# Loading the adjacency matrix of a four-layer graph kernel in one transfer instead of four

### What does this kernel compute?

```python
h = jnp.maximum(_layernorm(x, axis=-1), 0.0)
# first layer, n = 512
A_norm = A + jnp.eye(n)
deg = jnp.sum(A_norm, axis=0) + jnp.sum(A_norm, axis=1) - jnp.diagonal(A_norm)
dinv = jax.lax.rsqrt(deg)
A_hat = A_norm * dinv[:, None] * dinv[None, :]
agg = jnp.einsum('nm,bmd->bnd', A_hat, features)
h = jax.nn.relu(_batchnorm(x @ W1.T + b1, g1, be1))    # x = agg, over all graphs
out = _batchnorm(h @ W2.T + b2, g2, be2)
```

### Which lines change?

The four transfers of `adj` become one transfer with 8 KB a partition on SyncE's queue, and all that waited for a row tile waits for it. `x` of the first graph goes onto ScalarE's queue, ahead of the small vectors. VectorE's first instructions change order: the statistics of the first graph stand ahead of the row sums.

```diff
-        s_A = [sem(f"adj_rows_loaded_{t}") for t in range(NT)]
+        s_A = [sem("adj_loaded")]
...
-            for t in range(NT):
-                sp.dma_start(As[:, t], d["adj"][:, t]).then_inc(s_A[t], 16)
-                if t == 0:
-                    load_x(0)
+            sp.dma_start(As[:], d["adj"]).then_inc(s_A[0], 16)
             load_x(1)
             load_x(2)
...
-                pool.wait_ge(s_A[t], 16)
+                pool.wait_ge(s_A[0], 16)
...
-                pe.wait_ge(s_A[t], 16)
+                pe.wait_ge(s_A[0], 16)
...
         def _(act):
+            act.dma_start(X[:, 0], d["x"][:, 0]).then_inc(s_xl[0], 16)
             act.dma_start(vec[:], d["vectors"]).then_inc(s_vec, 16)
...
-                dve.wait_ge(s_A[t], 16)
+                dve.wait_ge(s_A[0], 16)
...
+            stats_of(0, 0).then_inc(s_mv, 1)
+            aggregated(0)
             row_sum(0)
-            stats_of(0, 0).then_inc(s_mv, 1)
             row_sum(1)
-            aggregated(0)
+            ln_rstd(0)
             row_sum(2)
-            ln_rstd(0)
             row_sum(3)
```

### Where does the old version spend its time?

One profiled execution on the slowest core, in us unless ns is written; L12 is line 12 of the kernel. 1 busy time (PEld: TensorE's weight loads), 2 busy tenths in 40 slices (PEclk: granted clock), 3 DMA queues, 4 the chain that ended last, 5 costly groups with the idle time before them and its releaser, 6 DMA issues.

```text
span 295.2 us, 3964 instructions; the slowest of 8 cores (292.6 to 295.2 us)
## 1 busy us (share of the span) xinstructions
PE 278.2 (94%) x1362; PEld 224.4 (76%) x1362; DVE 202.5 (69%) x529; ACT 168.4 (57%) x332; POOL 142.4 (48%) x166
## 2 busy tenths in 40 slices
PE   6699998999998799999999989889999999999996
PEld 6688886888873345688878676677889898888896
DVE  1588889899589978774656498975758857514412
ACT  2476997779855999267338545455836125423430
POOL 1438759978823467924988989900006401000000
PEclk9999999999999999999999999999999999999999
DMA  6998000000140000000030000003000000000002
GB/s 105 332 340 299 7 0 3 0 1 0 51 200 1 0 0 1 2 0 0 2 129 13 0 3 0 0 3 124 1 2 0 0 2 0 0 2 0 0 0 73
DMA packets 4196, 12.54 MB, mean 42 GB/s; under 512 B 592, under 2 KB 2000, under 8 KB 3280
## 3 DMA queue, kind: packets, MB, share of 16 engines
q1 hardware_dynamic: 4032, 12.26, 12.7%
q10 hardware_dynamic: 144, 0.02, 0.1%
HBM read 11.76 MB, written 0.52 MB: 42 GB/s over the span
## 4 chain that ended last, share of the span: by engine, by line
PE 74%; DVE 15%; ACT 5%; issue 3%; DMA 2%; POOL 1%; POOLq 0%; DVEq 0%; ACTq 0%
PE bank L56 18%; PE bank L58 17%; PE bank L57 17%; PE bank L958 6%; PE bank L1340 3%; PE bank L1934 2%; PE bank L485 2%; DMA H<-adj_dram 2%; DVE HN_lo L1474 1%; DVE p_diag L1089 1%; DVE WqT_lo L1763 1%; DVE lstm_cell L1437 1%; DVE bank L1435 1%; ACT lstm_gate_g L1383 1%; PE bank L1298 1%
## 5 line engine op out<-in xcount | busy, mean ns | idle before, releaser
L56 PE MATMUL bank<-AhT_hi,HN_hi 128*128 128x512 f32 x64 | 25.3, 396 | 1.5 <-POOL HN_lo L399 1.1
L579 ACT ACTIVATE XN<-x_rest,shift,rstd 128x128 f32<-128x128 f32 x56 | 23.1, 487 | 5.7 <-DVE shift L664 5.7
L57 PE MATMUL bank<-AhT_lo,HN_hi 128*128 128x512 f32 x64 | 24.9, 390 | 0.0
L1024 ACT ACTIVATE Y<-H,bn_shift,bn_scale 128x512 f32<-128x512 f32 x32 | 23.6, 806 | 2.3 <-PE bank L958 1.2
L58 PE MATMUL bank<-AhT_hi,HN_lo 128*128 128x512 f32 x64 | 24.9, 390 | 0.0
L958 PE MATMUL bank<-Y,W2T 128*128 128x512 f32 x48 | 21.8, 596 | 1.1 <-ACT Y L1024 1.1
L1383 ACT ACTIVATE bank<-bank,lstm_bias 128x256 f32<-128x256 f32 (+2 forms) x28 | 15.0, 537 | 12.7 <-PE bank L1340 9.6
L610 ACT ACTIVATE H<-bank,vec 128x512 f32<-128x512 f32 x32 | 21.1, 684 | 0.8 <-PE bank L58 0.3
L399 POOL TENSOR_TENSOR HN_lo<-XN,HN_hi 128x512 fp32r<-128x512 f32 (+1 forms) x14 | 17.8, 1268 | 6.7 <-DVE HN_hi L718 6.7
L711 DVE BATCH_NORM_STATS2 st<-H 128x6 f32<-128x512 f32 x30 | 18.8, 679 | 0.2
L958 PEld LDWEIGHTS bank<-Y,W2T 128*128 128x128 f32 x48 | 8.9, 190 | 11.6 <-issue 7.2
(11 more groups left out here) (351 smaller groups left out, 883.3 us busy)
## 6 DMA issues: line engine op xcount, KB each, us to landing
x_rest<-x_dram SPq DMA_DIRECT2D x3, 1024.0 KB, 12.8
H<-adj_dram SPq DMA_DIRECT2D x4, 256.0 KB, 8.1
AT_raw<-adjT_dram SPq DMA_DIRECT2D x1, 1024.0 KB, 17.6
P_raw<-adj_dram SPq DMA_DIRECT2D x1, 1024.0 KB, 19.9
WihT<-L_WihT_dram SPq DMA_DIRECT2D x1, 1024.0 KB, 5.5
WqT_raw<-adjT_dram SPq DMA_DIRECT2D x1, 1024.0 KB, 5.4
WhhT<-L_WhhT_dram SPq DMA_DIRECT2D x1, 768.0 KB, 7.0
X<-x_dram SPq DMA_DIRECT2D x2, 256.0 KB, 7.0
```

The lines of the kernel that those rows point to most:

```text
L56: nc.tensor.matmul(out, w[0], m[0], start=first, stop=False)
L57: nc.tensor.matmul(out, w[0], m[1], start=False, stop=False)
L579: last = nc.scalar.activation(XN[s][:, t], xin(2 * q + s)[:, t], ACT.Relu, bias=shift[:, s, t:t + 1], scale=rstd[:, s, t:t + 1])
L1024: nc.scalar.activation(Y1[b % 4][:, h], H1[:, h, b], ACT.Relu, bias=bn_shift[:, h:h + 1], scale=bn_scale[:, h:h + 1]).then_inc(s_y, 1)
```

### How long did it take before?

| | before |
|---|---|
| time, median of 3 | 297.98 us |
| profiled execution, its time / its span | 297.02 us / 295.2 us |
| busy share of TensorE / VectorE / ScalarE / GpSimd | 94% / 69% / 57% / 48% |
| chain that ended last, share of TensorE | 74% |

### What was predicted before the run?

The start of the first aggregation was taken as bound by adj's load and the column sums: landing at 7.1 us against an even point of 7.9 ends them some 0.8 us earlier, giving 297.2 us, within 295.6 and 299.0.

### Faster or slower?

Change in run time: +1.4%.

The changed kernel takes 302.11 us (median of 4 runs, 301.55 to 302.19) against 298.05 us before: 1.0137 times as long, 95% interval 1.0112 to 1.0163, or some 4.1 us more. It is slower, and most of the loss arises in the first 24 us. The profiled execution after took 302.19 us, with a span of 300.4 us on its slowest core (core 5); the granted clock (0.99 instead of 1.00) and the busy shares over the whole span hardly differ (TensorE 93% instead of 94%).

What follows compares the result with a forecast made beforehand.

Steps and rivals of the forecast that it cites:

- the strongest way to the other side: First load: low rate whatever the row size; adj and x land near 9.3 us, column sums end 1.4 us later, 299.4 us.
- ScalarE waited 2.22 us for the degrees, which absorbs it: ScalarE before the first aggregation: vectors behind x delay table loads and first normalization; its 2.22 us wait covers that.
- The landing of adj: Start of the kernel: the one transfer, 6.3 us plus up to 0.8 us for x beside it, lands at 7.1 us.
- the rows of 2 KB made the old load slow: Load of adj: four 2 KB transfers moved only 147 GB/s late in the load; 8 KB rows later run at 340.
- The column sums: Behind the load of adj: all 32 instructions take 7.3 us plus some 0.5 for the diagonal, ending 0.8 us earlier.
- The rest passes it on: Behind the first aggregation's start: mostly TensorE's chain, which should pass on the gain of some 0.8 us.

### Why was the prediction wrong?

The prediction gave 297.2 us, a small gain, with 299.4 us as the strongest way to the other side. The kernel took 302.11 us.

**The main cause.** ScalarE's queue now carries 256 KB of x and behind it the 24 KB of vectors, and the vectors land at 9.2 to 12.3 us instead of 5.0 to 6.9. ScalarE's first instruction waits for them; two table loads of 1.28 us follow, then the square root that the normalization of the first graph needs, and VectorE stands still for that root ahead of its last two row sums. So the degrees come at 18.25 us on the slowest core although the column sums are done at 15.57. With the wait for the vectors taken out and every transfer left where the change put it, the kernel took 299.25 us: 1.0035 times before instead of 1.0137, some 3.0 of the 4.1 us. That run takes out the late landing and the table loads behind it together; their shares are not separated. Nor is it the whole loss on every core: averaged over the 8 cores of the profiled executions, the first aggregation started at 18.1 us before, at 21.9 after and at 20.1 without the wait, so on the average core the late adj keeps some 2 us. But the time is that of the slowest core, and on the latest core these starts were 20.17, 23.81 and 21.10 us.

**The step that failed: "ScalarE waited 2.22 us for the degrees, which absorbs it".** The prediction saw that the vectors would stand behind x, and took ScalarE's idle time at one place as the price it could bear, without summing the new delay. On the slowest core the vectors came 6.6 us later than on the slowest before (5.68 to 12.26 us), three times that idle time. Two ways lead from there to the scaling of the rows. On ScalarE the normalization of the first graph, which its program has ahead of the root of the degrees, ended at 17.57 us, 1.7 us after the start of that root before (15.89). The prediction looked at this engine alone. On VectorE, by the changed order, the last two row sums, and so the degrees themselves, stand behind ScalarE's root for the first graph; the root of the degrees started at 18.52 us. That order was in the diff and in no term of the sum.

The Trainium skill, "ScalarE: Activation LUTs", section "What ACT_TABLE_LOAD costs", gives about 1283 ns for each such load whatever the set. By that the trace agrees: 1.28 us each, before and after; only their place in the chain is new.

**The landing of adj was mis-sized.** The prediction took 6.3 us from a 1 MB load in mid-kernel, plus 0.8 for x: 7.1. It was first used at 7.45 to 9.94 us over the cores; 9.1 us from issue to landing on the slowest. The early load ran at 214 to 258 GB/s beside x and other loads, not at the 340 that the prediction used: by 9.94 us this core had moved 1.78 MB, of which adj and that x are 1.31 MB. That the rows of 2 KB made the old load slow was read from one microsecond (147 GB/s, 7 to 8 us); in the next two the kernel before moved 318 and 408 GB/s, while three of its four transfers with such rows were still open. The load in mid-kernel was not a lone one either, as 768 KB were issued 0.37 us behind it, though another one with none behind it took 5.4 us, about the same. The prediction named a late adj, near 9.3 us, as its rival, and adj was that late; the reason given for it, that all cores start loading at once, no run here tests. And its price alone is small: with one transfer of adj and nothing else the kernel took 298.93 us, ratio 1.0023 (1.0001 to 1.0045), some 0.7 us where the rival had 1.4.

**The column sums were mis-sized too, the other way.** The prediction gave 7.3 us to the 32 instructions, at the rate of the slowest core before. On the slowest core after they took 5.2 us (10.38 to 15.57), and so ended no later than before on its slowest core. So a late adj by itself need not show there. The sum also stood on the core whose second tile came latest: it was used at 9.77 us there and at 6.69 to 8.76 us on the other seven. Averaged over the 8 cores the column sums ended at 13.4 us before and at 15.1 after.

**"The rest passes it on" was right in kind, with the sign turned.** The first aggregation started 3.64 us later on the latest core (20.17 to 23.81 us), and what follows took about as long as before: 276.0 to 276.8 us on the cores after, 275.0 to 276.8 before. The slowest core before had the shortest such rest (275.0), the slowest after 276.6, which is why the two profiled executions lie 5.2 us apart.

**Not foreseen: the wait also cost TensorE its clock.** Idle from 17.53 to 20.81 us, it was granted 0.50 to 0.54, and its 16 transposes took 3.24 us instead of 1.94. They began 2.92 us later than on the slowest core before (17.89 to 20.81 us) and the first aggregation 3.64 us later, so on this core some 0.7 us of the later start came in behind their beginning. With 16 more filling transposes they took 1.91 to 1.94 on every core and the kernel 301.51 us; the intervals of the two ratios (1.0063 to 1.0134 and 1.0112 to 1.0163) overlap, so the clock's share of the loss stays open.

**Not settled by swapping.** With the vectors ahead of x the kernel took 302.77 us, no better: x then landed 2.7 to 3.8 us after the vectors, and VectorE's statistics of x stood ahead of the row sums on which the column sums depend. With all four row sums put first besides, it took 300.19 us. So the loss goes with a second transfer on ScalarE's queue that lands late, whichever it is, and with an order of instructions in which ScalarE or VectorE waits for it ahead of the scaling. How much of it VectorE's new order makes is open, as the changed transfers with its former order were not run. Why the second transfer lands that late was not tried by itself.

### What carries over to other kernels?

A transfer put ahead of another on a queue delays the other, and the small one behind may be what an engine's first instruction waits for: follow each delayed semaphore through every engine in order, and add the delays up before calling any of it absorbed. Idle time at one instruction is slack only for delays smaller than it, and only if nothing upstream of that same wait moves too. A load's time read in mid-kernel is no price for the kernel's first load, when many transfers are in flight: here 1 MB took 5.5 us in mid-kernel and 9.1 us at the start.

### What did the runs show of the hardware?

Where first uses show it, the first transfer on ScalarE's queue landed with the first one on SyncE's queue, whatever their sizes. The 24 KB of vectors came with the 256 KB tile of adj before (first uses 0.2 us apart on each core), with the 1 MB of adj when only that was made one transfer (8.69 and 8.89 us on the slowest core), and the 256 KB of x with the 1 MB of adj in the changed kernel (9.94 and 10.10). The Trainium skill, "DMA: Bandwidth & Descriptors", section "Queues, rings and completion order", says that both queues run on the same 16 DMA engines, and that a transfer's semaphore increment on such an engine lands only after every earlier write of that engine, across its queues. By that rule the increment of a small transfer can wait for writes of a large one on the other queue; the 0.2 us between them, at 256 KB and at 1 MB of adj alike, fit it, but no run here separates it from other reasons. The second transfer on ScalarE's queue came 1.4 to 2.2 us after the first when it was the 24 KB of vectors (1.3 to 2.8 us with more filling transposes and the same transfers), and 2.7 to 3.8 us when it was the 256 KB of x (2.4 to 4.0 us with the row sums put first).

The granted clock in the records did not always go with the durations: on the slowest core of the changed kernel it reads 1.00 at 10 to 15 us, while 8 of the same column-sum instructions took 1.91 us at 10.94 and 1.06 us at 14.28. On core 0 of the same execution the 8 took 1.91 us as well at 12.29 us, at a granted clock of 0.50. So 1.91 us is the duration at half the clock, and the reading of 1.00 beside it on the slowest core does not fit; what is behind that was not found. The rate from which the prediction priced the column sums was this slow one: 1.91 us for 8, at a reading of 1.00, on the slowest core before.
